# Weighted sum of a cross-attention over values kept with zero gaps, on the whole PE array

**Trace summary.** The page is one execution under the profiler, slowest core; times in us unless marked ns, Lnnn a source line. Parts: engine busy times, 40 slices in busy tenths (PEclk is TensorE's granted clock), DMA queues, the critical chain, the costliest instruction groups (busy, mean ns, idle before and its releaser), DMA issues. The chain is left out here.

```text
span 1102.5 us, 21049 instructions
## 1 busy us (share of the span) xinstructions
PE 884.7 (80%) x7639; PEld 635.4 (58%) x7639; DVE 621.0 (56%) x1493; ACT 545.3 (49%) x1268; POOL 308.1 (28%) x215
## 2 busy tenths in 40 slices
PE   2538967999999999962977979189996999996555
PEld 1234654676667677751645646178885676765234
DVE  5675265556654545444433434577775555555886
ACT  3645445666665656640322323244444666665576
POOL 2223555877850000001144243062000510000140
PEclk9858988999999999975988989599999999998688
DMA  4210214777850000027977981230000500000001
GB/s 164 77 38 12 102 44 147 255 271 270 291 197 0 0 0 0 1 66 278 380 262 307 406 341 49 71 123 20 0 0 0 204 2 1 0 1 1 0 1 34
DMA packets 25916, 121.78 MB, mean 110 GB/s; under 512 B 3968, under 2 KB 8272, under 8 KB 21136
## 3 DMA queue, kind: packets, MB, share of 16 engines
q1 hardware_dynamic: 23840, 115.48, 29.4%
q0 software_dynamic: 2016, 5.51, 1.4%
HBM read 98.57 MB, written 22.41 MB: 110 GB/s over the span
## 5 line engine op out<-in xcount | busy, mean ns | idle before, releaser
L943 ACT ACTIVATE c_prob<-c_prob,c_negmax 112x375 f32<-112x375 f32 x192 | 115.1, 601 | 58.4 <-DVE c_negmax L1050 39.5
L1050 DVE CUSTOM_DVE_ANT_0 c_prob<-bank,c_maskbias 112x375 f32<-112x375 f32 x128 | 65.4, 544 | 40.7 <-issue 40.7
L785 PE MATMUL bank<-ident,c_prob 112*125 112x112 f32 x576 | 84.9, 284 | 0.0
L799 PE MATMUL bank<-c_pT,c_v 125*64 125x112 f32 x1152 | 76.3, 268 | 0.5 <-issue 0.4
L785 PEld LDWEIGHTS bank<-ident,c_prob 112*125 112x125 f32 x576 | 70.3, 188 | 9.7 <-issue 0.3
L799 PEld LDWEIGHTS bank<-c_pT,c_v 125*64 125x64 f32 x1152 | 55.9, 136 | 32.2 <-issue 26.7
L1180 POOL TENSOR_TENSOR arena_a<-arena_a 128x1408 f16<-128x1408 f32 (+1 forms) x24 | 70.6, 2944 | 3.5
L973 ACT COPY c_pT<-bank 125x336 f32<-125x336 f32 x96 | 41.9, 436 | 52.0 <-PE bank L785 51.3
L774 PE MATMUL bank<-c_kT,c_qT 64*112 64x375 f16 x576 | 65.9, 334 | 1.6 <-DVE c_qT L1038 1.3
L932 ACT CAST c_kT<-bank 128x375 f16<-128x375 f32 x96 | 45.4, 472 | 43.5 <-PE bank L747 43.5
L164 PE MATMUL bank<-xT,arena_b 128*128 (+1 forms) x1152 | 64.0, 216 | 2.6 <-PEq L2171 2.1
(11 more groups left out here) (292 smaller groups left out, 1988.1 us busy)
## 6 DMA issues: line engine op xcount, KB each, us to landing
arena_a<-moe SPq DMA_DIRECT2D x11, 1408.0 KB, 9.8
m_extra<-moe SPq DMA_DIRECT2D x10, 1408.0 KB, 9.6
arena_a<-in_moe SPq DMA_DIRECT2D x16, 704.0 KB, 5.5
moe<-arena_a SPq DMA_DIRECT2D x16, 704.0 KB, 3.8
staging<-in_ctxT SPq DMA_DIRECT2D x16, 562.5 KB, 3.8
arena_a<-moe SPq DMA_DIRECT2D x11, 768.0 KB, 5.6
m_extra<-moe SPq DMA_DIRECT2D x10, 768.0 KB, 6.2
arena_a<-in_moe SPq DMA_DIRECT2D x8, 768.0 KB, 5.5
```

Source lines behind the costliest of these rows:

```text
L785: ins = nc.tensor.transpose(bank[0:CT, 4 + g, t * TOK:(t + 1) * TOK], prob[:, 2 * (s % 2) + g, t * CT:(t + 1) * CT], n.ident[0:TOK, 0:TOK])
L799: ins = nc.tensor.matmul(bank[g * DH:(g + 1) * DH, 6 + parity, s * TOK:(s + 1) * TOK], v[:, parity, t, (2 * s + g) * DH:(2 * s + g + 1) * DH],
L943: nc.scalar.activation(prob[:, slot, :], prob[:, slot, :], ACT.Exp, scale=-1.0, bias=negmax[:, slot:slot + 1], accum_out=total[:, parity, ...
L1050: nc.vector.tensor_tensor_reduce(out=prob[:, slot, :], in0=bank[0:TOK, 2 + g, 0:CTX], in1=maskbias[:], scale=-1.0, scalar=3e38, op0=ALU.ad ...
```

**Starting point.**

- time, median of 3 runs: 1102.68 us (1100.44 to 1104.12)
- profiled execution: 1104.27 us, its span 1102.5 us
- TensorE matmul busy: 884.7 us (80%), 7639 records
- TensorE weight load busy: 635.4 us (58%)
- VectorE, ScalarE, GpSimd busy: 621.0, 545.3, 308.1 us
- weighted sum, L799 (matmul): 1152 records, 76.3 us, mean 268 ns
- weighted sum, L799 (weight load): 1152 records, 55.9 us, mean 136 ns
- copy of values, L949 (ScalarE): 72 records, median 562 ns

**Reference program.**

```python
dots = jnp.einsum('bhnd,bhmd->bhnm', q, k) * scale
dots = jnp.where(mask, dots, -jnp.inf)          # layer 0 only
attn = jax.nn.softmax(dots, axis=-1)
out = jnp.einsum('bhnm,bhmd->bhnd', attn, v)    # the weighted sum
return out.transpose(0, 2, 1, 3).reshape(...) @ Wo + bo
```

**Patch.** Values are kept as 64 columns of the first head, 64 columns of zeros, 64 columns of the second. The first head multiplies the first 128 columns, the second the last 128, and both add into all 128 partitions of the bank, where the zeros add nothing to the other head's half. GpSimd writes the zeros once in each stage, and TensorE waits for them in its first units. To make room, the matrix of ones moves into a part of an arena that is free by then, and is filled in the second cross-attention.

```diff
-        nc.gpsimd.memset(n.ones[:], 1.0)                      # recurrent layer
...
-    v = sb("v", [CT, 2, NCT, 512])
+    v = sb("v", [CT, 2, NCT, 4, 3, DH])
...
     @block.gpsimd
     def _(pool):
+        nc.gpsimd.memset(v[:, 0, :, :, 1, :], 0.0).then_inc(S("v_gaps"), 1)
+        nc.gpsimd.memset(v[:, 1, :, :, 1, :], 0.0).then_inc(S("v_gaps"), 1)
+        if layer == 1:
+            nc.gpsimd.memset(n.ones, 1.0)
...
-                if not early:
+                if early:
+                    pe.wait_ge(S("v_gaps"), 2)
+                else:
                     pe.wait_ge(S("normal"), unit)
...
             for t in range(NCT):
                 for g in range(2):
-                    ins = nc.tensor.matmul(bank[g * DH:(g + 1) * DH, 6 + parity, s * TOK:(s + 1) * TOK],
-                                           v[:, parity, t, (2 * s + g) * DH:(2 * s + g + 1) * DH],
-                                           pT[:, 2 * (s % 2) + g, t, :], start=t == 0, stop=t == NCT - 1)
+                    ins = nc.tensor.matmul(bank[:, 6 + parity, s * TOK:(s + 1) * TOK],
+                                           v[:, parity, t, s, g:g + 2, :].rearrange("p a x -> p (a x)"),
+                                           pT[:, 2 * (s % 2) + g, t, :], start=t == 0 and g == 0,
+                                           stop=t == NCT - 1 and g == 1)
...
-            nc.scalar.copy(v[:, parity, t, :], bank[0:CT, to, :]).then_inc(S("v_read"), 1)
+            nc.scalar.copy(v[:, parity, t, :, 0:3:2, :], bank[0:CT, to, :]
+                           .rearrange("p (c g x) -> p c g x", g=2, x=DH)).then_inc(S("v_read"), 1)
...
+        n.ones = n.arena_b[1][:, 4096:4096 + 2 * P].bitcast(F32)
-        n.ones = sb("ones", [P, P])
```

**Forecast.** TensorE was taken to bound both cross-attention stages. The weighted sum's 96 groups losing a mean 0.625 us gave 60 us; less 5 us for entering the halves and a few for waits, about 52 us: 1155 us, range 1141 to 1167.

**Effect.** Run time went up by 4.7%.

The changed kernel takes 1151.92 us (median of 4 runs, 1150.04 to 1154.59) against 1101.56 us for the kernel before on the same chip (4 runs): a ratio of 1.0469, with a 95% interval of 1.0414 to 1.0523. It is 50.4 us slower; 1155 us had been forecast.

A forecast was written before the change was run, and what follows sets the result against it.

The forecast's parts named there:

- TensorE sets the pace in both cross-attentions: Steady part of both cross-attention stages: TensorE busy 263.00 of 263.00 us and 144.33 of 145.00 us, so its added work reaches the end.
- the layout, the zeroing and the copy cost nothing: Copy of values with gaps, zeroing on GpSimd and moved ones lie beside TensorE's path; put at nothing.
- twelve full-width records take 1.33 us: Weighted sum: twelve records at 0.111 us, the linear attention's price for a full-width F32 record with 112 moving columns.
- every fourth group loses 0.70 us: Weighted-sum groups not followed by full-width work lose 0.70 us each; the other three of four lose 0.60 us.
- 5 us come back on entering the halves: Before the weighted sum: entering the column halves costs something that goes away; 5 us taken off the loss.
- a few us more go to short waits which a slower group hides: Short waits of TensorE would be hidden by the slower groups; a few us taken off the loss.
- The other side, about 1095 us if a record's price did not follow its width,: Weighted sum: twelve records still take 0.63 us, 0.10 us goes after 72 groups; faster by over 0.3% got 0.05.
- The price of the groups, 60 us: Weighted sum in both cross-attentions: mean loss of 0.625 us a group, times 96 groups, is 60 us.

**Why the prediction was right, and where its terms were off.**

**The main cause.** The two heads of a pair had used the two column halves of TensorE at the same time; with zeros filling the other half, every record takes the whole array and they go one after another. A group, the twelve records of a pair of heads, went from 0.73 to 1.33 us from its first start to that of full-width work behind it. A kernel in which ten of twelve records were sent to one half, with the same 64 weight columns each, the same moving columns and the same count, took 1137.94 us, 36.5 us more than the kernel before; its group lasted 1.11 us instead of 0.73 us. The four added steps of the longer half took 0.38 us, 0.095 us each: a group in halves is as long as its longer half, which had six steps before. The Trainium skill, "TensorE: Matmul & The Clock Gate", Part 3, says that small matmuls placed at different positions of the array run concurrently; by that rule, the trace agrees, with two records under way in the first 0.04 us of a group before and one after.

**That TensorE sets the pace in both cross-attentions: right.** Its matmuls were busy for 263.00 of 263.00 us and 144.33 of 145.00 us before, and for 299.00 of 299.00 and 162.18 of 163.00 us after. The two stretches of the weighted sum grew by 53.3 us in the profiles, and the kernel by 50.4 us: the slower groups went into the end.

**That the layout, the zeroing and the copy cost nothing: right.** With all of them kept and only the products put back into halves, the kernel took 1100.69 us, a ratio of 0.9975 (0.9945 to 1.0005) to the kernel before.

**That twelve full-width records take 1.33 us: right, and taken from the right place.** The linear attention's F32 product gave 0.111 us a record before the change; the changed groups take 1.33 us. But that price was told as that of 112 moving columns. With ten of twelve records cut to 56 moving columns the group still took 1.28 us and the kernel 1154.39 us, so the price is not that of the moving columns. The load of 128 weight columns is what stays; that the load sets the price is argued, not shown. A record with 64 weight columns takes 0.095 us a step in its half. As an estimate from these rows, going one at a time adds 6 x 0.095 = 0.57 us to a group, and the dearer full-width record 12 x 0.016 = 0.19 us; less the 0.73 - 0.57 = 0.16 us of entering and leaving the halves, these are the 0.60 us by which it grew.

**That every fourth group loses 0.70 us: off.** It was worked out as 1.33 - 0.63 us. Those groups are followed by the spread of the inverse (line 820 of the kernel after), which still uses column halves, so the switch moved to their end rather than going away: they take 1.52 us and lose 0.89 us, 24 x 0.19 = 4.6 us more than in the sum. The spread itself, which now enters the halves anew, grew from 0.87 to 0.92 us, another 1.2 us.

**That 5 us come back on entering the halves: too small, and one place was missed.** The work ahead of the other 72 groups fell from 1.22 to 1.13 us (where it is the projection of values), about 6.5 us, and transposes that follow a group directly fell from 0.74 to about 0.66 us, some 3.5 us over 40-odd groups. So about 10 us came back where 5 had been taken off. The rows then give 72 x 0.60 + 24 x 0.89 + 1.2 - 6.5 - 3.5 = 55.8 us, beside 53.3 us in the two stretches. The Trainium skill, "TensorEngine Tiling (Array Packing)", Tiling Modes, says that a change of the tiling mode drains TensorE; by that rule, the trace agrees, at 0.09 us on entering and 0.10 us on leaving. A kernel that kept the whole array but only the first head's products took 1092.2 us, 10.4 us under the kernel before (4 to 20 us by the interval): about what leaving the halves was worth, net of the switches that only moved, beside the 60 us that the second head's products then add.

**That a few us more go to short waits which a slower group hides: not there.** From the first to the last weighted sum of the two layers TensorE's matmuls were idle for 0.5 of 414 us before the change and for none of 466 us after it, so there was hardly a wait to hide.

**The other side, about 1095 us if a record's price did not follow its width,** did not come: the group went from 0.63 to 1.33 us and more. The measured 1151.92 us lies 3.1 us under the forecast of 1155 us. The price of the groups, 60 us, was sound; that the rest came out so near is in part luck, as the fourth groups and the spread (5.8 us more than in the sum) and the switches (5 us less) nearly cancel, and the few us for waits had no ground.

**What to carry to other kernels.**

Two products that write different partition halves of PSUM with 64 weight columns each can be one step of TensorE, not two; before widening them with zeros, read the step from one group's first start to the next group's, and compare it with a full-width product of the same type elsewhere in the trace. Leaving the halves does save the switch on both sides (about 10 us net here, for 96 groups), but only where the neighbours are full-width too. What counts in a group that uses halves is its longer stream, so keep the two even and in alternating order.

**What the runs showed that was not expected.**

With the loops swapped, so that six records in a row go to one half, I expected a group of about 1.1 us and a kernel at 1145 to 1150 us; it lasted 0.97 us with the halves' exit in it, and the kernel took 1122.02 us. In that run records of one half started ahead of earlier ones of the other: one of the spread of the inverse started at 328.00 us, and one of the weighted sum, earlier in program order, at 328.05 us. That they do so because the half of the earlier one is still taken fits the 0.97 us, but is not shown by itself.

A full-width F32 record did not get cheaper with fewer moving columns: 12 records with mostly 56 columns took 1.28 us, with 112 columns 1.33 us. Here the moving columns hardly count; that the load of 128 weight columns sets the step is the likeliest reading, and a run at full width with fewer weight columns, which would settle it, was not made.
